# A four-slot pipeline of batches, and the output matrix applied to turned read-outs, in a retention and mixture-of-experts block

### What does this kernel compute?

```python
v = out32 @ W_write.T                    # per head: (512, 64)
S = einsum('bcd,bkd->bck', rk_c, wk_c)   # scores in a chunk
intra = einsum('bck,bkd->bcd', S * M, v_c)
inter = einsum('bij,bcj->bci', W, rk_c) * g_p[:, :, None]
W_new = g_C * W + einsum('bci,bcj->bij', v_c * g_w, wk_c)
reads = alpha * (inter + intra)
attn = h + reads @ W_read.T
x = x + ga * attn                        # ga: gate of the batch
h = layernorm(x) * (1 + cb) + sb
x = x + gb * moe(h)                      # two of eight experts per token, weights by softmax
```

### Which lines change?

- A batch goes through four slots instead of three: the normalized second `xhat` is turned, modulated and routed a slot later, ranks and places another one. The rows ring has 5 buffers instead of 4, and the loops have one slot more; GpSimd's scatters move too.
- The values are made by `W_write` alone (128 columns). New `reads` makes the read-outs turned (features on partitions): states and kept scores are collected in one bank, ScalarE copies them to `reads_t`, and `mix` multiplies them with a gated output matrix. The states keep only the diagonal blocks of the heads. The product of the two matrices in the prologue (`make_mix_base`, `copy_mix_base`) goes.
- Adding epsilon to the variances moves from VectorE to GpSimd; the two expert weights of a token move from VectorE to ScalarE.
- In the prologue the decay is loaded earlier and in one piece, the mask powers come ahead of the first normalizing, the clipping of `lag` is on GpSimd, the experts' first weights are turned in slot 1 instead of slot 0, and `Gelu` on a small tile runs behind the first stage instead of in the prologue.

```diff
-        XR, RR = 4, 4
+        XR, RR = 4, 5
...
-        mix_w = sb("mix_w", [P, 2, 3, P])
-        z = sb("z", [P, NC, H * P])
+        mix_w = sb("mix_w", [P, 2, 2, P])
+        z = sb("z", [P, NC, P])
+        reads_t = sb("reads_t", [P, T])
         kept = sb("kept", [P, H, T])
...
                 def values(n):
                     pe.wait_ge(h_ready, n + 1)
-                    pe.wait_ge(mix_w_ready, n + 1)
-                    wait(pe, h2_row_ready, 2 * (n - 2) + 1)
-                    wait(pe, place_step, 2 * (n - 2))
+                    pe.wait_ge(small_ready, 1)
+                    wait(pe, place_step, 2 * (n - 3))
                     for i in range(NC):
-                        last = mm(bank[3 + i // 2][:, (i % 2) * H * P:(i % 2 + 1) * H * P],
-                                  h_t[:, n % 2, i * P + 1:(i + 1) * P + 1],
-                                  mix_w[:, n % 2, 0:2, :].rearrange("p a d -> p (a d)"), start=True, stop=True)
-                        if i % 2:
-                            last.then_inc(z_made, 1)
+                        last = mm(bank[3][:, i * P:(i + 1) * P], h_t[:, n % 2, i * P + 1:(i + 1) * P + 1], wwt[:],
+                                  start=True, stop=True)
+                    last.then_inc(z_made, 1)
 
...
                 def updates(n):
                     pe.wait_ge(wk_ready, n + 1)
-                    pe.wait_ge(z_copied, 2 * (n + 1))
+                    pe.wait_ge(z_copied, n + 1)
                     wait(pe, states_ready, 2 * n)
+
                     for i in range(NC - 1):
-                        for h in range(H):
-                            last = mm(bank[5][h * DH:(h + 1) * DH, i * P:(i + 1) * P],
-                                      wk_g[:, i * P + h * DH:i * P + (h + 1) * DH],
-                                      z[:, i, h * P:(h + 1) * P], start=True, stop=True)
+                        last = mm(bank[5][:, i * P:(i + 1) * P], wk_g[:, i * P:(i + 1) * P], z[:, i, :],
+                                  start=True, stop=True)
                     last.then_inc(updates_made, 1)
 
-                def mix(n):
+                def reads(n):
                     pe.wait_ge(kept_ready, 2 * (n + 1))
                     pe.wait_ge(states_ready, 2 * (n + 1))
                     pe.wait_ge(rk_ready, n + 1)
+                    if n == 0:
+                        pe.wait_ge(gate_rows_copied, 1)
+                    if n == 1:
+                        pe.wait_ge(weights_copied, 4)
+                    wait(pe, h2_row_ready, 2 * (n - 2) + 1)
+
+                    for i in range(1, NC):
+                        mm(bank[4][:, i * P:(i + 1) * P], state[:, i - 1, :], rk_g[:, n % 2, (i - 1) * P:i * P],
+                           start=(i == 1), stop=False)
+                    for i in range(NC):
+                        cols = slice(i * P, (i + 1) * P)
+                        for h in range(H):
+                            half = slice(h * DH, (h + 1) * DH)
+                            last = mm(bank[4][half, cols], z[:, i, half], kept[:, h, cols], start=False, stop=(i == NC - 1))
+                    last.then_inc(reads_made, 1)
+
+                def mix(n):
+                    pe.wait_ge(mix_w_ready, n + 1)
+                    pe.wait_ge(reads_copied, n + 1)
                     wait(pe, x1_ready, n)
                     for i in range(NC):
                         dst, cols = bank[6][:, i * P:(i + 1) * P], slice(i * P, (i + 1) * P)
-                        mm(dst, h_t[:, n % 2, i * P + 1:(i + 1) * P + 1], mix_w[:, n % 2, 2, :], start=True, stop=False)
-                        if i:
-                            mm(dst, rk_g[:, n % 2, (i - 1) * P:i * P], state[:, i - 1, :], start=False, stop=False)
-                        for h in range(H):
-                            last = mm(dst, kept[:, h, cols], z[:, i, h * P:(h + 1) * P], start=False, stop=(h == H - 1))
+                        mm(dst, h_t[:, n % 2, i * P + 1:(i + 1) * P + 1], mix_w[:, n % 2, 1, :], start=True, stop=False)
+                        last = mm(dst, reads_t[:, cols], mix_w[:, n % 2, 0, :], start=False, stop=True)
                     last.then_inc(mixed, 1)
...
                 def gate_mix(n):
                     pe.wait_ge(diagonal_ready, n + 1)
-                    if n == 0:
-                        pe.wait_ge(mix_base_ready, 1)
-                    else:
-                        pe.wait_ge(kept_ready, 2 * (n - 1) + 1)
-                    for h in range(H):
-                        last = mm(bank[1][:, h * P:(h + 1) * P], mix_t[:, h, :], mix_w[:, n % 2, 2, :],
-                                  start=True, stop=True)
-                    last.then_inc(mix_w_made, 1)
+                    wait(pe, kept_ready, 2 * (n - 1) + 1)
+                    mm(bank[1 if n else 6][:, 0:P], wr_sb[:], mix_w[:, n % 2, 1, :], start=True, stop=True).then_inc(mix_w_made, 1)
...
+                turn_small_weights()
                 turn_xhat(0)
-                turn_small_weights()
                 turn_gates()
-                make_mix_base()
-                gate_mix(0)
-                pe.wait_ge(gate_rows_copied, 1)
-
-                for s in range(B + 2):
-                    a, b, e = three(s), three(s - 1), three(s - 2)
+
+
+
+                for s in range(B + 3):
+                    a, b, c, e = (three(s - k) for k in range(4))
                     if b is not None:
-                        if b == 0:
-                            pe.wait_ge(weights_copied, 4)
-                        mix(b)
+                        reads(b)
+                    if c is not None:
+                        turn_xhat2(c)
                     if a is not None:
                         values(a)
                         turn_keys(a)
+                    if s == 0:
+                        gate_mix(0)
+                    if b is not None:
+                        mix(b)
+                    if a is not None:
                         scores(a)
                         updates(a)
-                    if s == 0:
-                        for q in range(4):
-                            turn_weights(q)
+                    if c is not None:
+                        route_and_turn(c)
                     if e is not None:
                         ranks(e)
                     if s + 1 < B:
                         gate_mix(s + 1)
-                    if b is not None:
-                        turn_xhat2(b)
-                    if s + 1 < B:
                         turn_xhat(s + 1)
-                    if b is not None:
-                        route_and_turn(b)
+                    if s == 1:
+                        for q in range(4):
+                            turn_weights(q)
...
+                def copy_reads(n):
                     wait(act, mixed, n)
-                    for j in range(2):
-                        act.wait_ge(z_made, 2 * n + j + 1)
-                        activation(z[:, 2 * j:2 * j + 2, :].rearrange("p a d -> p (a d)"), bank[3 + j][:],
-                                   ACT.Copy).then_inc(z_copied, 1)
+                    act.wait_ge(reads_made, n + 1)
+                    activation(reads_t[:], bank[4][:], ACT.Copy).then_inc(reads_copied, 1)
...
+                    wait(act, reads_made, n)
+                    if n == 0:
+                        act.wait_ge(dve_const, 1)
+                    for h in range(H):
+                        half = slice(h * DH, (h + 1) * DH)
+                        last = activation(state[half, 0, half], bank[5][half, half], ACT.Copy)
+                    last.then_inc(state0_ready, 1)
...
                 def copy_mix(n):
                     act.wait_ge(mix_w_made, n + 1)
-                    activation(mix_w[:, n % 2, 0:2, :].rearrange("p a d -> p (a d)"), bank[1][:, 0:2 * P],
-                               ACT.Copy).then_inc(mix_w_ready, 1)
-
-                def lean_to_first(n):
+                    if n == 0:
+                        act.wait_ge(alpha_ready, 1)
+                    activation(mix_w[:, n % 2, 0, :], bank[1 if n else 6][:, 0:P], ACT.Copy,
+                               scale=alpha_row[:]).then_inc(mix_w_ready, 1)
+
+                def weights_of(n):
                     act.wait_ge(route_step, ROUTE_STEPS * n + 5)
+                    scattered_before(act, n)
                     activation(lean[:], half_gap[:], ACT.Tanh).then_inc(lean_ready, 1)
-
-                def decay_powers():
+                    act.wait_ge(lean_ready, n + 1)
+                    activation(row(n)[:, :, PA:PA + 1], lean[:].unsqueeze(2), ACT.Copy, bias=0.5, scale=0.5)
+                    activation(row(n)[:, :, PB:PB + 1], lean[:].unsqueeze(2), ACT.Copy, bias=0.5,
+                               scale=-0.5).then_inc(mixing_ready, 1)
...
+                mask_decays()
+                normalize_x(0)
...
-                for s in range(B + 2):
-                    a, b, e = three(s), three(s - 1), three(s - 2)
+                chunk_decays()
+
```

(162 more changed lines are left out.)

73 lines of the change are left out of this document (30 added, 43 removed).

### Where does the old version spend its time?

The page is one execution under the profiler, slowest core; times in us unless marked ns, Lnnn a source line. Parts: engine busy times, 40 slices in busy tenths (PEclk is TensorE's granted clock), DMA queues, the critical chain, the costliest instruction groups (busy, mean ns, idle before and its releaser), DMA issues.

```text
span 428.3 us, 11380 instructions
## 1 busy us (share of the span) xinstructions
PE 375.7 (88%) x3201; PEld 349.5 (82%) x3201; DVE 299.3 (70%) x1392; ACT 253.4 (59%) x768; POOL 240.8 (56%) x342
## 2 busy tenths in 40 slices
PE   6869999999999999997388999999999998999960
PEld 5667888788888888886277999999999998999950
DVE  5347888888888888866351578877787786778860
ACT  3775677666666666654321666666667666667630
POOL 5202255555555555544530377765877686777771
PEclk9999999999999999999659999999999999999995
DMA  4384547446667857656927588888888898988200
GB/s 136 84 253 128 164 153 219 123 153 187 219 209 193 180 195 187 181 177 147 360 80 247 165 271 266 260 276 261 277 272 262 271 286 245 281 266 272 72 3 0
DMA packets 66781, 85.44 MB, mean 200 GB/s; under 512 B 8184, under 2 KB 50496, under 8 KB 66720
## 3 DMA queue, kind: packets, MB, share of 16 engines
q1 hardware_dynamic: 59712, 66.87, 55.1%
q0 software_dynamic: 7008, 17.84, 11.5%
HBM read 53.68 MB, written 31.85 MB: 200 GB/s over the span
## 4 chain that ended last, share of the span: by engine, by line
PE 36%; issue 26%; POOL 18%; DMA 7%; ACT 6%; SPq 2%; DVE 2%; POOLq 1%; DVEq 0%; ACTq 0%
PE bank L590 14%; PE bank L599 13%; POOL region L1131 13%; DMA blk<-region 7%; POOL rstd L1121 4%; PE bank L407 3%; PE bank L583 2%; ACT g L758 2%; ACT xhat L627 1%; PE bank L527 1%; SPq L372 1%; POOL rows L1137 1%; SPq L289 1%; DMA alpha_row<-in_L_attn_log_alpha 1%; PE bank L402 1%
## 5 line engine op out<-in xcount | busy, mean ns | idle before, releaser
L1218 POOL DMA_INDIRECT out<-o_b,blk x91 | 91.9, 1010 | 35.8 <-issue 31.4
L758 ACT ACTIVATE g<-bank,rec 128x128 f32<-128x128 f32 x364 | 103.4, 375 | 1.7 <-PE bank L599 1.6
L590 PE MATMUL bank<-ht,rec 128*128 128x128 f32 x728 | 96.6, 276 | 2.4 <-ACT g L758 1.4
L599 PE MATMUL bank<-w2t,g 128*128 (+1 forms) x728 | 96.1, 275 | 0.2 <-DVE y_b L1085 0.2
L590 PEld LDWEIGHTS bank<-ht,rec 128*128 128x128 f32 x728 | 88.4, 192 | 3.2 <-issue 2.0
L599 PEld LDWEIGHTS bank<-w2t,g 128*128 128x128 f32 x728 | 88.6, 192 | 0.4 <-issue 0.4
L1131 POOL DMA_INDIRECT region<-rows,slots x64 | 64.0, 1001 | 35.2 <-DVE slots L888 23.1
L1121 POOL TENSOR_TENSOR rstd<-var_eps,minus_half 128x4 f32<-128x4 f32 x32 | 33.3, 1039 | 71.1 <-DVE var_eps L796 71.1
L751 ACT ACTIVATE ht<-bank 128x128 f32<-128x128 f32 x91 | 25.2, 277 | 72.3 <-PE bank L583 72.3
L1080 DVE SCALAR_TENSOR_TENSOR y_b<-bank,blk,u_b 128x128 f32<-128x128 f32 x91 | 31.9, 350 | 41.4 <-DVE u_b L1069 21.6
L1209 POOL TENSOR_TENSOR f_b<-y_b,blk 128x128 f32<-128x128 f32 x91 | 41.9, 461 | 28.2 <-DVE y_b L1085 25.7
(11 more groups left out here) (168 smaller groups left out, 612.7 us busy)
## 6 DMA issues: line engine op xcount, KB each, us to landing
rec<-records SPq DMA_DIRECT2D x91, 258.0 KB, 4.2
blk<-region SPq DMA_DIRECT2D x91, 194.0 KB, 3.7
records<-w1b SPq DMA_DIRECT2D x56, 129.0 KB
region<-blank SPq DMA_DIRECT2D x29, 194.0 KB
x_in<-in_L_attn_out SPq DMA_DIRECT2D x16, 256.0 KB, 9.6
rows<-gate_rows_dram SPq DMA_DIRECT2D x16, 256.0 KB, 9.3
w_raw<-in_L_ffn_w SPq DMA_DIRECT2D x8, 256.0 KB, 6.3
out<-o_b,blk POOLq DMA_INDIRECT x91
```

Of the source, the lines that this page charges most:

```text
L590: last = mm(bank[1 + i % 2][:, j * P:(j + 1) * P], rec[:, i % CR, column(j):column(j) + P], ht[:, i % 2, :], start=True, stop=True)
L599: last = mm(bank[3 + i % 2][:, (j // 2) * P:(j // 2 + 1) * P], g[:, i % 2, j, :], w, start=(j % 2 == 0), stop=(j % 2 == 1))
L758: activation(g[:, i % 2, j, :], bank[1 + i % 2][:, j * P:(j + 1) * P], ACT.Gelu, bias=rec[:, i % CR, bias(j):bias(j) + 1]).then_inc(g_read ...
L1218: nc.gpsimd.indirect_dma_start(out_rows, bass.IndirectOffsetOnAxis(blk[:, i % BR, TOKEN:TOKEN + 1].bitcast(U32), 0), o_b[:, i % OR, :], No ...
```

### How long did it take before?

| | us |
|---|---|
| Median of 3 runs | 435.83 |
| Lowest and highest run | 433.09, 437.72 |
| Profiled execution: its time | 430.05 |
| Profiled execution: its span | 428.3 |
| Busy of the span: PE, DVE, ACT, POOL | 375.7, 299.3, 253.4, 240.8 |

### What did the forecast say?

The prediction took a ring of engines to bound the first stage, at 10.2 us a slot. From 435.8 us it took 15 (slots) and 4 (prologue) and added 1.5 (additional slot): about 418 us, range 407 to 429.

### What happened to the run time?

Run time went up by 2.8%.

The changed kernel takes 445.75 us (median of 4 runs, 444.44 to 447.21), the kernel before 434.46 in the same comparison: a ratio of 1.028, 95% interval 1.023 to 1.032. It is slower, and lies above the range of the prediction. The profiled execution took 444.44 us, with a span of 442.4; the one of the kernel before took 430.05 us, with a span of 428.3, less than any of its four runs here, so the spans lie 14.1 us apart and the medians 11.3.

A forecast was written before the change was run, and what follows sets the result against it.

The forecast's parts named there:

- three engines form a ring: In the stage that writes the sixteen batches, a chain through the engines sets the slot: 11.38 us before, 10.2 expected.
- The rival: In the first stage, transfers too many for 9.94 us slots; with both rings deep, 424 us or more; no chance given.
- I give that 4 us: In the prologue, the product of the two matrices and its copies go, saving 4 us.
- The read-out: In each slot on PE, 3 full products and 8 of 64 columns cost about 1.5 us.
- the two parts of the ring: In a slot, read-out through mix takes about 5.8 us, then residual through states on DVE about 4.3.
- The additional slot: At the end of the first stage, one more slot, mostly empty, gives back 1 to 2 us.
- The gain of 15 us on the slots: In the first stage, 1.2 us less on some 13 full slots: 15 us.
- The strongest way to a slower end: In-order queues wait across four slots: slots about 11.5 us, additional slot 11 us, about 443 us; slower given 0.05.

### Why was the prediction wrong, and where it was right?

The main cause: the change moved the scatter of a batch (GpSimd's writing of its rows into the memory region) later by more than it lengthened the ring of row buffers that the scatters set free. The gate rows of a batch are loaded into such a buffer, and their load waits until the batch that used it last is scattered. Before, the gate rows of batch n waited for batch n-4, whose four scatters were issued in slot n-1. After it they wait for batch n-5, whose last two scatters are issued in slot n. One more buffer, but a slot less of slack. That wait stands in the in-order queue that also asks for x, the input of a batch; and the two late scatters stand in GpSimd's order behind the reciprocal deviation of the x of batch n+1. So a round closes: the x of batch n+1 lands, the scatters follow, then the gate rows of batch n and the x of batch n+3. In the trace after the change such a round lasts 25.7 us, of which a scatter takes 6.9 to land and x 10.4, and it serves two slots: that is 12.9 us a slot, and eight of the slots took 12.92 instead of the 9.94 that the engines need. Before, by the program, the round served three slots, which had 34.1 us for it (three of 11.38), and VectorE waited 2.8 us in all for x. With six buffers of x and six of rows, and the gate rows copied early, all thirteen full slots took 9.95 us and the kernel 413.56 us (0.956 of the time before, 0.950 to 0.962). With the early copy alone it took 437.31, so the two deeper rings together are worth about 24 us.

Point by point:

- *"three engines form a ring"* (TensorE, VectorE and ScalarE, with a step on GpSimd, set the length of a slot): this is the step that failed. For those engines it was right: a slot was forecast at 10.2 us and is 9.94 wherever nothing else holds it. But the count of what has to arrive in a slot put the transfers at nothing, and their round of 25.7 us for two slots set eight of them at 12.92. They had been in the trace before: the queue then waited 87.6 us in twelve waits for scatters ahead of the gate rows. It cost next to nothing, since VectorE waited only 2.8 us for x. That wait was off the path, and its slack was what the change spent: a slot less in the round, and shorter slots.
- A first account after the result, that the queue's wait for that one scatter is all of it, was too narrow. The ring of rows holds the slots up in two places: in the queue (gate rows) and on VectorE (the residual writes a row). With six buffers of rows alone the kernel took 434.45 us, with the gate rows one batch later in the queue 434.23, with six buffers of x alone 432.17. Each gave back about half of the 24 us that the late slots cost. With six of rows the round served three slots again, but x took up to 16.3 us to land and the round 38.2; with six of x (and the early copy) the residual waited for scatters. Only with both rings deep, and the early copy, did every full slot take 9.95.
- The rival, that the transfers are too many for slots of 9.95 us, fell: with both rings deep they fit, at a DMA share of 0.96 in one stretch. Taking the record stores out of the slots shortened the late slots by only 0.7 us, from 12.92 to 12.24. In the changed kernel the crowding lengthens the round a little; the order of the waits makes it.
- *"I give that 4 us"* for the prologue had the wrong sign. The product of the matrices did go, and the first values began at 12.53 instead of 16.36 us. But the copy of the gate rows moved behind the first slot's work, from 13.17 to 18.74, and the third x is asked for only after their store. VectorE waited 11.14 us for it, and TensorE, idle from about 26 to 35, ran at a granted clock of 0.5 (the 1.2 GHz level) in the page's slice from 33 to 44 us. The first residual came 2.95 us later and the second 9.7 us. With only that copy moved back the kernel took 437.31 us, 8.4 less; its first residual then came 3.2 us earlier than before the change, near the 4 that were forecast, but its second 1.8 later, with the turning of the experts' weights now in the slot between. What that turning costs by itself was not tested.
- The read-out was put at about 1.5 us. By the row that was used for it, six products of 64 columns in 0.88 us, it should have been 1.8 (three full products 0.67, eight of 64 columns 1.17), and it lasts 1.9 (67.40 to 69.32). It decided nothing: the two parts of the ring came out near their forecast, read-out to mix 5.56 us (67.40 to 72.96; 5.8 forecast) and residual to the next read-out 4.38 (63.02 to 67.40; about 4.3).
- *The additional slot* was forecast at 1 to 2 us and cost 0.2 that shows: from the last residual to the first product of the blocks it is 29.2 us, against 29.0 before.
- *The gain of 15 us on the slots* was right in size where nothing held them (1.44 us a slot, 1.2 forecast), but was had in six slots only, and eight others lost 12.3 us against the kernel before.
- *The strongest way to a slower end* was named well: in-order queues waiting for each other across the four slots, about 443 us with slots of about 11.5. All slower ends together were given 5 in 100. That its size is near the one measured, 445.75, is luck: it was added up from slots of 11.5 us and 11 us for the additional slot, where slots were 9.94 or 12.92 us, the additional slot cost 0.2, and the start was 9.7 us late at the second residual. What was missing was to look for the queue in which it would happen, and that could be counted in the diff: which batch each wait for a ring is for, and in which slot that batch now leaves.

The Trainium skill, on the page "DMA: Bandwidth & Descriptors" in the section "Anatomy of one DMA — SWDGE (gpsimd) path", says that the DMA engines do not wait on semaphores: a wait happens on the issuing sequencer ahead of the dispatch. The traces agree: the SP queue stood 92.2 us in ten waits for scatters, and the x behind them was not asked for until each had ended.

### What carries over to other kernels?

Where a pipeline gets more stages, count for every ring how many slots lie between the last use of a buffer and its next writing, including uses by a transfer that has to land; one more buffer for one more stage is not enough if the use also moves within its slot. Follow such a wait until it closes into a round, count the slots that one round serves, and compare its length with them: shorter slots leave less room, though the transfers stay as long. Look at every wait in an in-order transfer queue for what stands behind it, even where it costs nothing now. And when a deeper ring gives back half of a loss, look where the wait went before giving up the theory: here copying the gate rows early gave 8.4 us, six buffers of rows 11.3 and six of x 13.6 when each was made alone, and the three together 32.2.

### What was not expected of the hardware?

With both rings deep the transfers of the stage ran at a DMA share of 0.96 and 216 GB/s over 40 us with slots of 9.93 to 10.05 us, where 0.63 and 176 GB/s went with slots that waited for them: the share of busy DMA engines did not tell whether transfers were the limit. Adding epsilon on GpSimd took 235 ns each in the mean, 7.5 us in all; it stands in the chain of the late slots, with 0.23 us of a round of 25.7.
